# Row maxima of the second query tile: one-column matmuls in place of a copy and a DMA, with new masks and orders

### What does this kernel compute?

```python
def attention(X, ctx, mask, pad):            # X = layernorm(x): 256 x 512, 32 heads of 16, 8 key groups
    q = X @ Wq.T + bq
    k = ctx @ Wk.T + bk
    v = ctx @ Wv.T + bv
    scores = q @ k / sqrt(16)                # per head 256 x 256
    scores = where(mask | pad, -inf, scores)
    w = softmax(scores, axis=-1)             # needs a maximum per query row
    return (w @ v) @ Wo.T + bo
x = x + tanh(g_xattn) * attention(layernorm(x), ctx, mask, pad)
x = x + tanh(g_ffn) * ffn(layernorm(x))      # silu(gate) * up, then down; weights rounded to fp8
```

### Which lines change?

For tile 1 the `mrow` piece now issues the same eight one-column matmuls as for tile 0, and `nm` makes two ScalarE copies of one partition straight into `q_m`. The `put` DMAs, the buffer `nm` and their semaphores are gone. The product of the mask bytes moves from GpSimd to ScalarE (`mask_s`), and GpSimd's two sums become one instruction. VectorE makes the gate constants later (`gates` after the first 15 `mx` and `v`, not before `kl`). The order lists of all five queues are new; among them, two more `warm` matmuls, and GpSimd does two casts before `wo`.

```diff
--- before.py
+++ after.py
@@ -55,27 +55,26 @@
 
 
 SP_ORDER = order("""
-    x wk c*2 wq cols sel masks wq wv wo slab*2 units kput mput*2 rows qput*2 slab*2 put slab put slab put slab
-    put slab*5 y*4
+    x wk c*2 wq cols sel masks wq wv wo slab*2 units kput mput*2 rows qput*2 slab*10 y*4
 """)
 PE_ORDER = order("""
-    warm*18 xT warm*8 xT warm*2 k q*2 spk q*2 warm spq warm*4 spq mxh*2 q*2 mxh*2 q mxh q spq mxh*2 mrow v mxh
-    spq mxh v mxh mrow mxh sc mxh sc mxh*2 mrow sc mxh sc mxh wt*2 mxg mrow wt*2 sc mxg sc denT mxg wt sc mrow
-    mxg sc wt mxg wt*2 mrow mxg sc denT sc mxg wt mrow wt attT mxg sc*2 attT sc out mrow out wt*2 sc*2 wt sc x2T
-    wt*3 denT gu attT gu denT out attT gu out gu*2 down x2T gu*7 down*5
+    warm*21 xT warm*8 xT k warm*5 q spk q*3 warm spq q mxh*2 spq q mxh q mxh*2 q spq mxh mrow mxh v spq mxh*2 v
+    mxh sc mxh*2 mrow sc mxh wt mxh mrow mxh sc mxh sc mxg sc wt mxg mrow wt sc mxg wt mrow sc mxg wt*2 denT mxg
+    wt attT sc mxg sc mrow wt sc mxg sc denT mxg wt*2 attT sc wt mrow out*2 mrow wt sc*3 wt denT x2T sc attT wt*3
+    gu denT gu attT out gu out gu*2 down x2T gu*7 down*5
 """)
 ACT_ORDER = order("""
-    ld_ident warm wk ch xh ch wq xh wq gates kh pad_m mask_k qh spk wq qh wq spq_lo wv spq wo qh wo qh spq nm spq
-    nm exp*2 nm exp*2 nm un exp*3 nm exp un nm exp*2 nm ath exp ath exp*2 nm un exp*3 h2h un th ath th fh ath fh
-    th fh th*2 fh*2 h2h th*2 fh th fh th fh th fh th fh th fh*2
+    ld_ident warm wk ch xh ch wq*2 gates xh kh mask_s pad_m mask_k wq qh spk qh wq spq_lo wv wo spq qh wo qh spq
+    nm spq exp nm exp nm exp*3 nm exp un nm exp ath exp*2 nm un exp*2 ath exp nm*2 exp un exp*2 h2h exp ath un
+    th*2 ath fh*2 th fh th fh th fh h2h th fh th*2 fh th fh th fh th fh th fh*2
 """)
 DVE_ORDER = order("""
-    stats1*2 ln1 wk cl ln1 xl cl wq columns xl wq gates kl mask_m spk ql*2 spq_hi mx*4 ql mx ql mx*4 v mx*11 atT
-    mx*8 atT mx*2 atl mx*2 atl x2 stats2 ln2 h2l atT ga atl ff atT ga ff fl atl fl ga ff x2 fl stats2 ga ff ln2
-    ga fl ff fl h2l ga ff ga fl ff ga fl ff ga fl ff ga fl ff ga fl ff ga fl ff fl y*4
+    stats1*2 ln1 wk cl ln1 cl xl wq columns wq xl kl spk ql mask_m ql spq_hi mx*3 ql mx*2 ql mx*5 v mx*5 gates
+    mx*9 atT mx*2 atl mx*4 atT mx*2 atl x2 stats2 ln2 atT h2l atl atT ga ff ga ff atl fl*2 ga ff x2 fl stats2 ga
+    ff ln2 fl ga ff fl h2l ga ff fl ga ff ga ff fl ga fl ff ga fl ff ga fl ff ga fl ff y*2 fl y*2
 """)
 POOL_ORDER = order("""
-    power1*2 mask_q wql*2 wvl wo cast wo cast xb cast*5 power2 cast*5 power2 ya*2
+    power1*2 mask_q wql*2 wvl cast*2 wo*2 xb cast*10 power2*2 ya*2
 """)
 CAST_BY = {"Pool": tuple(range(12)), "DVE": (), "ACT": ()}
 DOWN = [(0, range(0, 6), 0), (0, range(6, FT), 0), (1, range(0, 6), 0), (1, range(6, FT), 0), (1, range(0, 6), 1),
@@ -160,7 +159,6 @@
         pad_m, mask_m = sb("pad_m", [P, L], f16), sb("mask_m", [P, 2, L], f16)
         va = sb("va", [P, TT, G, 32], f32)
         mn, junk = sb("mn", [P, TT, CHUNKS, 8], f16), sb("junk", [P, 2, 2, L], bf16)
-        nm = sb("nm", [8, CHUNKS, P], f16)
         un, rden, att = sb("un", [P, 2, D], f32), sb("rden", [P, 2, 16], f32), sb("att", [P, 2, 2 * P], f32)
         at_h, at_l = sb("at_h", [P, KT, L], f16), sb("at_l", [P, KT, L], f16)
         x2 = xb
@@ -215,7 +213,7 @@
         spread_ready, spread_done = sem("spread_ready"), sem("spread_done")
 
         m_ready, m_free, mrow_ready = sem("m_ready"), sem("m_free"), sem("mrow_ready")
-        nm_done, rows_put = sem("nm_done"), [sem(f"rows_put{i}") for i in range(CHUNKS)]
+        nm_done = sem("nm_done")
         t_ready, exp_done, w_ready, un_done = sem("t_ready"), sem("exp_done"), sem("w_ready"), sem("un_done")
         den_ready, recip_done, att_done = sem("den_ready"), sem("recip_done"), sem("att_done")
         attT_ready, at_high, at_low, out_ready = sem("attT_ready"), sem("at_high"), sem("at_low"), sem("out_ready")
@@ -312,12 +310,6 @@
                     sp.dma_start(k_m[high_rows, n, :, :],
                                  mask_m[high_rows, n, :].rearrange("p (o l) -> p o l", o=1).broadcast_to(
                                      [64, G, L])).then_inc(mask_put, 16)
-                if name == "put":
-                    sp.wait_ge(nm_done, CHUNKS + n + 1)
-                    if n == 0:
-                        sp.wait_ge(q_put, 32)
-                    for b in range(2):
-                        sp.dma_start(q_m[MAX_ROW:MAX_ROW + 1, n, b, :, :], nm[4 * b:4 * b + 4, n, :]).then_inc(rows_put[n], 16)
                 if name == "y":
                     t, half = divmod(n, 2)
                     part = slice(half * L, (half + 1) * L)
@@ -348,13 +340,9 @@
                     pool.wait_ge(vareps[i], n + 1)
                     pool.tensor_tensor(rs[:, i, n:n + 1], ve[:, i, n:n + 1], mhalf[:, :], ALU.pow).then_inc(rstd[i], 1)
                 if name == "mask_q":
-                    pool.wait_ge(ld_masks, 16)
-                    pool.tensor_scalar(mask_s[:, :, :].rearrange("p i l -> p (i l)"), masks_u8[:, 0:3 * L], -BIG, 1.0,
-                                       ALU.mult, ALU.mult).then_inc(mask_sum, 1)
                     pool.wait_ge(mask_sum, 1)
-                    for t in range(TT):
-                        pool.tensor_tensor(mask_q[:, t, :], mask_s[:, t, :], mask_s[:, TT, :],
-                                           ALU.add).then_inc(mask_q_ready, 1)
+                    pool.tensor_tensor(mask_q[:, :, :], mask_s[:, 0:TT, :], mask_s[:, TT:TT + 1, :].broadcast_to([P, TT, L]),
+                                       ALU.add).then_inc(mask_q_ready, 1)
                     pool.wait_ge(ld_ident, 16)
                     pool.tensor_copy(ident_b[:, :], ident[:, :]).then_inc(ident_ready, 1)
                 if name == "wql":
@@ -447,20 +435,23 @@
                     act.wait_ge(ld_masks, 16)
                     act.activation(pad_m[:, :], masks_u8[:, TT * L:(TT + 1) * L], ACT.Copy,
                                    scale=MASKED).then_inc(pad_m_ready, 1)
+                if name == "mask_s":
+                    act.wait_ge(ld_masks, 16)
+                    act.activation(mask_s[:, :, :].rearrange("p i l -> p (i l)"), masks_u8[:, 0:3 * L], ACT.Copy,
+                                   scale=-BIG).then_inc(mask_sum, 1)
                 if name == "gates":
                     act.wait_ge(ld_cols, 16)
                     act.activation(tg[:, :], cols[:, C_G:C_G + 2], ACT.Tanh).then_inc(tanh_g, 1)
                 if name == "nm":
                     t, m = divmod(n, CHUNKS)
                     act.wait_ge(mrow_ready, n + 1)
-                    if t == 0:
-                        for b in range(2):
-                            row = 64 * b + MAX_ROW
-                            last = act.activation(qs[row:row + 1, 0, 4 * m:4 * m + 4, :].rearrange("p i q -> p (i q)"), tpb[row:row + 1, :],
-                                                  ACT.Copy)
-                        last.then_inc(nm_done, 1)
-                    else:
-                        act.activation(nm[:, m, :], tpb[0:8, 0:P], ACT.Copy).then_inc(nm_done, 1)
+                    if n == CHUNKS:
+                        act.wait_ge(q_put, 32)
+                    for b in range(2):
+                        row = 64 * b + MAX_ROW
+                        to = q_m[MAX_ROW:MAX_ROW + 1, m, b, :, :] if t else qs[row:row + 1, 0, 4 * m:4 * m + 4, :]
+                        last = act.activation(to.rearrange("p i q -> p (i q)"), tpb[row:row + 1, :], ACT.Copy)
+                    last.then_inc(nm_done, 1)
                 if name == "exp":
                     act.wait_ge(t_ready, n + 1)
                     past(act, w_ready, n - WS + 1)
@@ -563,8 +554,8 @@
                     dve.tensor_copy(spread_q(2, 2), from_spread(2, 2)).then_inc(spread_done, 1)
                 if name == "mx":
                     (t, g), b = divmod(n // 2, G), n % 2
-                    if n % (2 * G) == 0:
-                        dve.wait_ge(mask_q_ready, t + 1)
+                    if n == 0:
+                        dve.wait_ge(mask_q_ready, 1)
                     dve.wait_ge(m_ready, n + 1)
                     for i in range(2):
                         at = 4 * b + 2 * (g % 2) + i
@@ -746,24 +737,18 @@
                     pe.wait_ge(m_free, 2 * G * t + 4 * (m + 1))
                     small_free(name, n)
                     pe.wait_ge(ident_ready, 1)
-                    if t == 0:
-
-                        for i in range(4):
-                            for b in range(2):
-                                row, at = 64 * b + MAX_ROW, 4 * b + i
-                                last = mm(tpb[row:row + 1, tile(i)], mn[:, 0, m, at:at + 1], ident_b[:, :],
-                                          start=True, stop=True)
-                        last.then_inc(mrow_ready, 1)
-                    else:
-                        mm(tpb[0:8, 0:P], mn[:, 1, m, :], ident_b[:, :], start=True, stop=True).then_inc(mrow_ready, 1)
+
```

(11 more changed lines are left out.)

### What did one profiled run look like?

How to read it: one execution, slowest core, us unless ns; L and a number is a source line. 1 busy time by engine, 2 the same in 40 slices (tenths; PEclk the granted TensorE clock), 3 DMA queues, 4 the chain that set the end, 5 groups by cost and what they waited for, 6 DMA issues and landing times.

```text
span 102.4 us, 2868 instructions; the slowest of 8 cores (97.9 to 102.4 us)
## 1 busy us (share of the span) xinstructions
PE 92.0 (90%) x1152; PEld 62.3 (61%) x1153; DVE 66.3 (65%) x236; ACT 54.6 (53%) x103; POOL 41.3 (40%) x44
## 2 busy tenths in 40 slices
PE   4994998899999949999939999999999999999970
PEld 1342486364634715466524668977876999985850
DVE  0038999589998646888770535378997476868331
ACT  5013869996979848457585295344254346362000
POOL 4005074899999088450055521476820000000500
PEclk9999999999999999999999999999999999999999
DMA  0999999999999997104795069897000000000211
GB/s 13 243 227 321 289 325 328 324 243 181 223 216 215 204 220 307 40 4 118 233 354 218 8 215 326 276 395 324 22 0 0 0 6 0 0 6 0 90 64 51
DMA packets 6076, 16.98 MB, mean 166 GB/s; under 512 B 624, under 2 KB 3184, under 8 KB 5872
## 3 DMA queue, kind: packets, MB, share of 16 engines
q1 hardware_dynamic: 5920, 16.74, 57.3%
q10 hardware_dynamic: 144, 0.07, 0.4%
HBM read 14.70 MB, written 0.52 MB: 149 GB/s over the span
## 4 chain that ended last, share of the span: by engine, by line
PE 71%; DMA 9%; DVE 9%; ACT 4%; issue 4%; SPq 1%
PE mxb L865 12%; PE quad L881 10%; PE quad L865 7%; DMA xin<-in_x 6%; PE avb L813 6%; PE quad L779 4%; PE mxb L732 4%; DMA q_m<-nm 3%; PE tpb L693 3%; PE mxb L838 3%; PE quad L786 3%; PE quad L796 2%; PE mxb L740 2%; PE mxb L664 2%; ACT ws L467 2%
## 5 line engine op out<-in xcount | busy, mean ns | idle before, releaser
L571 DVE CUSTOM_DVE_ANT_0 junk<-mxb,mask_q 128x256 bf16<-128x256 f32 x64 | 23.4, 420 | 6.3 <-PE mxb L740 4.2
L467 ACT ACTIVATE ws<-quad 128x1024 f32<-128x1024 f32 x16 | 16.1, 1025 | 4.4 <-PE quad L786 2.1
L664 PE MATMUL mxb<-warm_pe 128*128 128x512 bf16 x32 | 10.3, 484 | 1.3 <-POOL warm_pe L331 1.3
L813 PE MATMUL avb<-ws,va 128*32 128x128 f32 x256 | 9.5, 277 | 1.5 <-issue 1.4
L881 PE MATMUL quad<-wd,f_hl 128*128 128x256 fp8e4 (+1 forms) x72 | 10.7, 308 | 0.0
L491 ACT ACTIVATE th<-mxb,tanh_s 128x128 f32<-128x128 f32 x16 | 5.0, 364 | 9.2 <-PE mxb L865 9.2
L881 PEld LDWEIGHTS quad<-wd,f_hl 128*128 128x128 f16 x72 | 7.0, 98 | 3.1
L391 POOL TENSOR_TENSOR xin<-xin,xb 128x256 f32<-128x256 f32 x2 | 1.4, 728 | 18.5 <-DVE xin L642 18.5
L813 PEld LDWEIGHTS avb<-ws,va 128*32 128x32 f32 x256 | 6.5, 109 | 3.8 <-issue 3.1
L865 PE MATMUL mxb<-h_h,wg 128*128 128x128 f16 x64 | 8.0, 219 | 0.0
L865 PE MATMUL mxb<-h_l,wu 128*128 128x128 f16 x64 | 8.0, 219 | 0.0
(11 more groups left out here) (151 smaller groups left out, 217.6 us busy)
## 6 DMA issues: line engine op xcount, KB each, us to landing
st_f<-in_gate_w SPq DMA_DIRECT2D x3, 768.0 KB, 10.7
st_f<-in_up_w SPq DMA_DIRECT2D x3, 768.0 KB, 13.3
st_f<-in_down_w SPq DMA_DIRECT2D x2, 768.0 KB, 9.6
st_wq<-in_Wq_t SPq DMA_DIRECT2D x2, 512.0 KB, 9.5
st_wo<-in_Wo_t SPq DMA_DIRECT2D x1, 1024.0 KB, 12.4
st_wq<-in_gate_w SPq DMA_DIRECT2D x1, 768.0 KB, 5.6
st_wo<-in_up_w SPq DMA_DIRECT2D x1, 768.0 KB, 6.0
st_wq<-in_down_w SPq DMA_DIRECT2D x1, 768.0 KB, 12.1
```

Of the source, the lines that this page charges most:

```text
L467: act.activation(ws[:, n % WS, :, :, :].rearrange("p b j q -> p b (j q)"), quad[:, score_banks(n), :], ACT.Exp, scale=1.0 / SSC).then_inc( ...
L571: last = dve.tensor_tensor_reduce(junk[:, n % 2, i, :], mxb[:, b, L * i:L * (i + 1)], mask_q[:, t, :], -1.0 / SM, 3.4e38, ALU.add, ALU.min ...
L664: mm(mxb[:, 0, :], warm_pe[:, 0:P], warm_pe[:, :], start=True, stop=True)
L813: last = mm(avb[32 * j:32 * (j + 1), tile(g % 4)], va[:, kt, g, :], weights(n, kt, j), start=kt == 0, stop=kt == TT - 1)
```

### What were the times without the change?

| | before |
|---|---|
| median of 2 runs | 104.43 us (104.18 to 104.68) |
| the profiled execution: time, span of its slowest core | 104.48 us, 102.4 us (core 4) |
| spans of cores 0 to 7 | 98.9, 102.2, 99.6, 98.3, 102.4, 97.9, 101.2, 98.2 us |
| busy on core 4: TensorE, VectorE, ScalarE, GpSimd | 92.0, 66.3, 54.6, 41.3 us |
| share of the chain that ended last: TensorE, DMA, VectorE | 71%, 9%, 9% |
| TensorE busy from 48 to 54 us: cores 1, 2, 4, 5, 6 | 5.24, 5.12, 4.15, 5.45, 5.11 us of 6 |
| core 4, 9 to 20 us: TensorE, VectorE, ScalarE busy | 9.70, 9.85, 8.92 us of 11 |
| core 4, 34 to 54 us: ScalarE busy | 12.97 us of 20 |
| mask for the maxima on GpSimd: product of 768 elements a partition, sums | 0.84, 1.73 us |
| constants from the gates on VectorE (three instructions) | 0.93 us |

### What did the forecast say?

Between 20 and 99 us the kernel was taken as bound by TensorE's fixed list; 1.74 us of DMA wait less 0.7 of added matmuls gave about 1.0 us won, the front nothing net: 103.5 us, range 101.9 to 104.8.

### Did it help?

Slower: a run takes 5.0% more time than it did.

| | before | changed |
|---|---|---|
| time, median of all runs | 104.62 us (10 runs) | 109.85 us (11 runs) |
| ratio to before | | 1.050, 95% interval 1.045 to 1.055: slower |
| span of the slowest core in the profiled run | 102.4 us | 108.0 us (core 5; the others 103.1 to 107.7) |
| TensorE busy on that core | 92.0 us | 93.7 us |
| ScalarE busy on that core | 54.6 us | 58.8 us |

The account below looks back on a forecast made before the run.

Parts of the forecast that it names:

- TensorE's idle time: Between 20 and 99 us, what can be won; the largest idle stretch is at the maxima of tile 1.
- the new orders may close a few tenths more: The new order lists may win a few tenths more, but other cores that end late have less to win.
- the 1.74 us wait for the put DMA: At tile 1's maxima, TensorE's visible wait for the DMA, within a chain of about 4.2 us; the change removes that DMA.
- The ScalarE copies that were to be mostly hidden: At tile 1's maxima, 3.6 us more on ScalarE, mostly hidden in its 7 us free from 34 to 54 us.
- my sum: On the slowest core, 1.74 us of DMA wait less 0.7 us of added matmuls: about 1.0 us won.
- The front, which gives nothing net: Ahead of the keys VectorE loses 0.93 us of gate constants; ScalarE gains a mask product, about 0.9 us, and a weight copy.
- my strongest way to the other side: Some 2 us more before ScalarE's key spread starts all about 1 us later, longer copies hold up exponentials: 105.0 us; no chance given.

Follow-up runs that it names:

- the maxima's part alone: Kernel before with only tile 1's eight one-column matmuls and two ScalarE copies, no put DMAs, other orders as before: 105.73 us, ratio 1.012.
- the run with both moves: Changed kernel with GpSimd's root ahead of the last five casts and tile 1's query copies issued about 3 us later: 104.82 us, ratio 0.994.

### Why was the prediction wrong?

I predicted 103.5 us, a gain of about 1.0, from TensorE's idle time. The kernel took 109.85, a ratio of 1.050.

**The main cause.** The change put a number that TensorE needs next, the reciprocal root of the second layernorm, behind all twelve casts in GpSimd's list, where the last cast waits for the last weight load. TensorE then stood idle for 0.9 to 4.6 us, 2.9 in the mean of the cores, and fell to the lower clock behind it on six of the eight; before, that wait was zero. From the variance that this root is made of to the end, the kernel took 4.0 us more than before in the mean of cores 4 to 7 (43.5 to 47.5), and ahead of it 0.7 us more. With the root moved ahead of the last five casts and nothing else, the time fell to 1.034 times that of the kernel before (five runs, 1.012 to 1.040); with GpSimd's whole list as before it was 1.032 (1.025 to 1.039). With the root moved behind all casts in the kernel before, and nothing else, the time rose from 104.0 to 119.5 us.

**The second loss.** The rest is a loss that the first partly hides. TensorE ran out of instructions at about its 698th, for 1.6 to 2.4 us on four cores of the changed kernel and for 1.9 to 3.0 us on all eight once the root was ahead, there with the clock falling on five. The 16 KB load of its next instructions had waited for 7.8 to 9.3 us while the DMA engines were full, the query copies (the two `qput` DMAs of tile 1's queries) among what they moved. With the root ahead and the query copies issued about 3 us later, the stop was gone but for 0.2 us on one core, and the ratio was 0.994 (0.988 to 1.000). With the copies later alone it was 1.072, as the root's wait grew to 5.2 to 6.3 us. That the early copies are the whole cause of this stop is not shown: it differs between executions and perhaps between chips, and on the chip of these two runs, with the copies early and the root ahead but four weight loads held back, it had only 0.5 us in the mean.

**The step that failed.** It was "the new orders may close a few tenths more": a term that I put at a small gain measured as about 5 us of loss. I weighed the new lists by what each engine does, and never asked of each piece which wait now stands ahead of it. The diff showed it: `cast*5 power2 cast*5 power2` had become `cast*10 power2*2`, and the casts' waits for DMA, up to 5.6 us each, were on GpSimd's own timeline of the kernel before. None of that needed a run.

**TensorE's idle time as the thing to win.** Right as far as it went: with the change's maxima the 1.74 us wait for the put DMA was gone. But I took the wait labelled "issue", 1.4 us on core 4 and 1.0 on core 0 before, for a constant. It was an instruction load that came late already. Such stops, 1.4 to 1.7 us at one place or another, were on cores 1, 4 and 6 before, which had the three longest spans.

**The ScalarE copies that were to be mostly hidden.** This was wrong in the old order. With the maxima's part alone TensorE waited 0.9 and 0.7 us for the row copies and 1.0 us more at the second layernorm, and the kernel took 1.012 times (1.004 to 1.021) the time of before, where my sum had a gain of 1.0 us. I had divided ScalarE's load by its free time, and the copies stand in front of transposes that need their PSUM bank. In the changed order the matching waits are 1.0 and 0.7 us.

**The front, which gives nothing net.** This held about, as did the verdict on my strongest way to the other side, a ScalarE front that delays all by 1 us. From the first root of the first layernorm to the variance of the second it took 51.2 us before (7.98 to 59.19, core 4) and 50.2 in the change (8.55 to 58.77, core 5), with a nameless stop of 1.4 and 1.6 us in it. In the mean of cores 4 to 7 it is 49.8 and 50.5 us, and the stops in it have 0.4 and 1.4 us. Up to that point the change was late by no more than these stops; it lost most of its time behind it. That other side was not the one that came.

**The range.** 101.9 to 104.8 us held no case in which an order goes wrong, and 0.07 for slower was too little for a diff that rewrites five lists of instructions.

### What carries over to other kernels?

When a diff reorders a queue, look for short pieces that another engine waits for and ask what they now stand behind; a piece behind a DMA wait costs the rest of that DMA, however small it is. A stop of TensorE with no releaser in the middle of a run of matmuls is worth a look at the instruction queue in the DMA view: if a packet there ends just before TensorE goes on, see which bulk copies were issued ahead of it; here the stop was gone with them issued 3 us later. A stop can hide another one behind it, so undo them together before judging either.

### What did the runs show of the hardware?

- The second load of TensorE's instructions took 0.5 to 9.3 us from TensorE's passing of about its 442nd recorded instruction to the start of its packet, with the DMA engines at a share of about 1.1 by 512 B and 1 KB packets, and about 1.3 us once started. TensorE stopped whenever it came to about the 698th before the packet's end, or less than about 1 us behind it. Two stops of 1.4 and 1.7 us at about the 1,466th and one of 1.0 us at the 954th have the same form. The Trainium skill's page "DMA: Bandwidth & Descriptors", section "Queues, rings and completion order", has each DMA engine go round between its queues a packet at a time, by which one would not expect bulk copies on one queue to hold up a load on another for long. The waits of 7.8 to 9.3 us, in which some 80 packets passed on each engine (1,331 in 8.9 us on 16 engines), are long for that, but how many of the profile's packets make one turn, and where in the path the waits arise, no run shows.
- That wait was 0.5 to 6.1 us on the 24 cores where TensorE passed the 442nd just ahead of the issue of the second query copy (by 0.01 to 0.02 us; the kernel before, with its root late, and with the maxima's part alone). Where it passed 0.22 us or more behind that issue, as in the kernels with the new orders and the early copies, it was 7.3 to 9.3 us on 21 of 32 cores and 2.5 to 6.8 on the others. With the copies 3 us later it was 1.5 to 4.7 us on 14 of 16 cores, and 6.2 and 8.0 on two. That the order of the two decides it is what the rows suggest and no run shows by itself.
- VectorE's instructions can take several times as long beside one of GpSimd's. Making `xn` of the second layernorm (128x512) took 0.55 us on all cores of the kernel before and of the changed one, and 1.66 to 1.67 us on all cores of the four runs in which a cast ran beside it. A product of 128x12 took 0.16 us on core 7 of the run with both moves, and 2.02 us on core 4, where it ended 0.03 us behind a GpSimd subtraction of 2.12 us; the wait of 1.6 us for VectorE's maxima stands behind it.
- With GpSimd's whole order as before, six cores had a stop of 2.7 to 3.8 us, and on five of them the granted clock was down behind it; one, with 2.7, kept 2.4 GHz. The spans were 104.3 to 106.1 us on those five, 103.4 on the one, and 99.8 and 101.0 on the two cores with a stop of 0 and 0.5 us.
